# Routed sweep of a mixture-of-experts kernel: ScalarE's and VectorE's operations within a piece in another order, and the token transposes in other places

## The edit

ScalarE and VectorE split the next expert's weight parts 0 to 2 later among the blocks; VectorE splits part 2 after the first token group of the next piece and the last hidden block, and part D0 before the first sum rather than after it; the second sum stands before the first result. The first transpose of the next piece's tokens stands before the last block's products instead of after them, the third one after the first down half, and it is left out where the next piece has no third group (`passed_x` keeps its semaphore's count). For this TensorE reads the size of the next piece, and the lists of pieces are one entry longer (the hunks of the list's helper tiles, `numbers`, `piece_expert`, `piece_this` and `piece_less`, one element longer each, are left out here).

```diff
...
@@ -1434,11 +1434,14 @@
 
                 for b in range(NI):
                     silu(b)
+                    if b == NI - 2:
+                        hi(2)
+                    if b == NI - 1:
+                        act.wait_ge(u_mm, p * NI + NI)
+                        x_hi(p + 1, 0)
                     h_hi(b)
-                    if b % 2 == 1 and b < NI - 1:
-                        hi(b // 2)
-                act.wait_ge(u_mm, p * NI + NI)
-                x_hi(p + 1, 0)
+                    if b == 2 or b == 4:
+                        hi(b // 2 - 1)
                 hi(NQ - 1)
                 for g in range(1, GROUPS):
                     x_hi(p + 1, g)
@@ -1513,13 +1516,17 @@
 
                 for b in range(NI):
                     h_mul(b)
+                    if b == NI - 1:
+                        x_lo(p + 1, 0)
                     h_lo(b)
-                    if b % 2 == 1 and b < NI - 1:
-                        lo(b // 2)
-                x_lo(p + 1, 0)
+                    if b == 2 or b == 4:
+                        lo(b // 2 - 1)
+                lo(2)
+                x_lo(p + 1, 1)
                 lo(NQ - 1)
-                for g in range(1, GROUPS):
-                    x_lo(p + 1, g)
+                x_lo(p + 1, 2)
+                lo(D0)
+
                 def absent():
                     dve.sem_inc(z_done[2], 1)
                     dve.sem_inc(zm_done[2], 1)
@@ -1530,9 +1537,8 @@
                     result(2)
 
                 total(0)
-                lo(D0)
+                total(1)
                 result(0)
-                total(1)
                 result(1)
                 third(dve, n, last, absent)
                 lo(D1)
@@ -1551,6 +1557,10 @@
                 for kb in range(KD):
                     mm = pe.transpose(psX[:, kb, :], xg[g][:, kb * P:(kb + 1) * P], ident[:])
                 mm.then_inc(turned_x, 1)
+
+            def passed_x(p, g):
+                pe.wait_ge(xlo, p * GROUPS + g)
+                pe.sem_inc(turned_x, 1)
 
             pe.wait_ge(back_done, 1)
             for n in range(STEP):
@@ -1580,6 +1590,8 @@
                     up(b, 0, psG, g_mm)
                     pe.wait_ge(h_done, p * NI + b + 1)
                     up(b, 1, psU, u_mm)
+                    if b == NI - 2:
+                        turn_x(p + 1, 0)
 
             def down(half, g):
                 q = D0 + half
@@ -1597,7 +1609,6 @@
                     n = pe.value_load(listed[0:1, 1, bass.ds(p, 1)], min_val=LEAST, max_val=MOST_UNITS)
                     pe.wait_ge(xlo, (p + 1) * GROUPS)
                     by_size(pe, n, lambda size: up_part(p, e, size))
-                    turn_x(p + 1, 0)
                     pe.wait_ge(wlo_done[D0], e + 1)
                     pe.wait_ge(hlo, p * NI + KH)
                     pe.wait_ge(z_done[0], p + 1)
@@ -1605,9 +1616,10 @@
                     turn_x(p + 1, 1)
                     pe.wait_ge(z_done[1], p + 1)
                     down(0, 1).then_inc(d0_mm, 1)
-                    turn_x(p + 1, 2)
                     pe.wait_ge(z_done[2], p + 1)
                     third(pe, n, lambda: down(0, 2).then_inc(d0_mm, 1), lambda: pe.sem_inc(d0_mm, 1))
+                    ahead = pe.value_load(listed[0:1, 1, bass.ds(p + 1, 1)], min_val=LEAST, max_val=MOST_UNITS)
+                    third(pe, ahead, lambda: turn_x(p + 1, 2), lambda: passed_x(p + 1, 2))
                     pe.wait_ge(wlo_done[D1], e + 1)
                     pe.wait_ge(hlo, p * NI + NI)
                     for g in range(2):
@@ -1630,7 +1642,7 @@
         token = k.sb("token", [P, z.NT], I32)
         plan = k.sb("plan", [P, 5, z.E])
         orders = k.sb("orders", [1, 5, z.E], I32)
-        listed = k.sb("listed", [1, 2, z.E + z.MOST], I32)
+        listed = k.sb("listed", [1, 2, z.E + z.MOST + 1], I32)
         transposed = k.ctx.enter_context(ExitStack())
         xT = [transposed.enter_context(nc.sbuf_tensor(f"xT{j}", [P, 2, z.KD, CHUNK], F32R)) for j in range(2)]
         with nc.sbuf_tensor("onehot", [P, z.NT, z.E], BF16) as onehot:
```

More of the change, by code:

```diff
@@ L779, in recurrence_sweep @@
         b2row = k.sb("b2row", [1, D])
-        numbers = k.sb("numbers", [1, z.E + z.MOST])
+        numbers = k.sb("numbers", [1, z.E + z.MOST + 1])
         last_place = k.sb("last_place", [1, z.E])
         less = k.sb("less", [1, z.E])
-        piece_expert = k.sb("piece_expert", [1, z.E + z.MOST])
-        piece_this = k.sb("piece_this", [1, z.E + z.MOST])
-        piece_less = k.sb("piece_less", [1, z.E + z.MOST])
+        piece_expert = k.sb("piece_expert", [1, z.E + z.MOST + 1])
+        piece_this = k.sb("piece_this", [1, z.E + z.MOST + 1])
+        piece_less = k.sb("piece_less", [1, z.E + z.MOST + 1])
         spare = k.sb("raw_spare", [P, TILES, D])
@@ L877, in _ @@
             pool.memset(tiny[:], TINY).then_inc(rows_set, 1)
-            pool.iota(numbers[:], [[1, z.E + z.MOST]], base=0, channel_multiplier=0,
+            pool.iota(numbers[:], [[1, z.E + z.MOST + 1]], base=0, channel_multiplier=0,
                       allow_small_or_imprecise_dtypes=True).then_inc(rows_set, 1)
```

## The computation

```python
# x: 8 x 1024 tokens of D = 512; E = 32 experts, I = 1024
logits = x @ gate_w
topk_ids = jnp.argmax(logits, axis=-1)
scores = jax.nn.sigmoid(jnp.max(logits, axis=-1))[:, None]
xs = x * scores
order = jnp.argsort(topk_ids)
sorted_x = xs[order]
g = ragged_dot(sorted_x, routed_gate_w, tokens_per_expert)
u = ragged_dot(sorted_x, routed_up_w, tokens_per_expert)
d = ragged_dot(silu(g) * u, routed_down_w, tokens_per_expert)
return (shared_out + d[inv])
...
x = x + s * silu(moe(xn))     # s: the recurrence's output
```

## Baseline

| | before |
|---|---|
| time, median of 3 runs | 4125.41 us (4124.67 to 4127.57) |
| profiled execution: its own time, its span | 4126.54 us, 4124.8 us |
| mean granted TensorE clock | 0.983 |
| PE busy (matmul) | 3911.6 us (95%) |
| DVE busy | 2089.6 us (51%) |
| ACT busy | 2017.3 us (49%) |
| POOL busy | 817.3 us (20%) |

### Its profile

One profiled execution on the slowest core, in us unless ns is written; L12 is line 12 of the kernel. 1 busy time (PEld: TensorE's weight loads), 2 busy tenths in 40 slices (PEclk: granted clock), 3 DMA queues, 4 the chain that ended last, 5 costly groups with the idle time before them and its releaser, 6 DMA issues. The chain is left out here.

```text
span 4124.8 us, 57312 instructions
## 1 busy us (share of the span) xinstructions
PE 3911.6 (95%) x19650; PEld 3317.9 (80%) x19651; DVE 2089.6 (51%) x3048; ACT 2017.3 (49%) x2696; POOL 817.3 (20%) x840
## 2 busy tenths in 40 slices
PE   7999999999989999999999999689998999899997
PEld 6888888888767788888888888579887888888887
DVE  4232323232446655555555555466666666666664
ACT  3222222222156666767667666444545455445443
POOL 2010111111023100000000000233434334344333
PEclk9999999999999999999999999799999999999999
DMA  4121121211130001100001000565666667666663
GB/s 162 64 82 71 76 76 74 79 71 71 41 92 31 31 31 49 43 31 31 31 31 58 34 31 10 172 213 197 218 209 238 209 214 241 214 211 232 223 215 118
DMA packets 271956, 466.40 MB, mean 113 GB/s; under 512 B 23306, under 2 KB 171403, under 8 KB 268052
## 3 DMA queue, kind: packets, MB, share of 16 engines
q1 hardware_dynamic: 234276, 346.48, 24.5%
q0 software_dynamic: 37616, 119.08, 8.2%
HBM read 364.73 MB, written 102.99 MB: 113 GB/s over the span
## 5 line engine op out<-in xcount | busy, mean ns | idle before, releaser
L87 PE MATMUL gate<-xT,w_hi 128*128 128x512 f32 x1536 | 601.2, 391 | 1.8 <-DVE b2all L990 1.8
L88 PE MATMUL gate<-xT,w_hi 128*128 128x512 f32 x1536 | 601.2, 391 | 0.0
L89 PE MATMUL gate<-xT,w_lo 128*128 128x512 f32 x1536 | 599.4, 390 | 0.0
L1288 DVE TENSOR_TENSOR wlo<-raw,whi 128x2048 fp32r<-128x2048 f32 x192 | 439.8, 2291 | 175.1 <-ACT whi L1284 145.2
L529 DVE TENSOR_TENSOR h_act<-h_act,psU 128x512 f32<-128x512 f32 x128 | 87.9, 687 | 682.2 <-PE psU L89 682.0
L1589 PE MATMUL tY<-whi,thT 128*128 128x512 f32 x1264 | 427.7, 408 | 0.0
L1284 ACT ACTIVATE whi<-raw 128x2048 fp32r<-128x2048 f32 x192 | 365.2, 1902 | 61.0 <-PE tY L1589 30.1
L87 PE MATMUL tG<-txT,whi 128*128 128x256 f32 (+2 forms) x1024 | 309.7, 302 | 47.5 <-ACT tsg L1413 36.0
L87 PEld LDWEIGHTS gate<-xT,w_hi 128*128 128x128 f32 x1536 | 288.9, 188 | 66.7 <-DVE b2all L990 3.4
L89 PEld LDWEIGHTS gate<-xT,w_lo 128*128 128x128 f32 x1536 | 289.2, 188 | 62.0
L88 PEld LDWEIGHTS gate<-xT,w_hi 128*128 128x128 f32 x1536 | 288.9, 188 | 60.2
(11 more groups left out here) (210 smaller groups left out, 8923.5 us busy)
## 6 DMA issues: line engine op xcount, KB each, us to landing
raw<-in_L_ffn_routed_gate_w SPq DMA_DIRECT2D x128, 512.0 KB
raw<-in_L_ffn_routed_up_w SPq DMA_DIRECT2D x128, 512.0 KB
raw<-in_L_ffn_routed_down_w SPq DMA_DIRECT2D x128, 512.0 KB
xT_dram<-xT SPq DMA_DIRECT2D x16, 2048.0 KB
xT<-xT_dram SPq DMA_DIRECT2D x14, 2048.0 KB
x_in<-in_L_attn_x SPq DMA_DIRECT2D x16, 1024.0 KB
xs_dram<-x_in SPq DMA_DIRECT2D x16, 1024.0 KB
ss_dram<-y_sb SPq DMA_DIRECT2D x64, 256.0 KB, 2.0
```

What stands on the lines that cost most here:

```text
L87: pe.matmul(out, w[0], x[0], start=start, stop=False)
L88: pe.matmul(out, w[0], x[1], start=False, stop=False)
L89: return pe.matmul(out, w[1], x[0], start=False, stop=stop)
L1288: dve.tensor_tensor(wlo[q][:], raw[q % RING][:], whi[q][:], ALU.subtract).then_inc(wlo_done[q], 1)
```

## Expected

TensorE was taken to set the routed sweep's time, with 99.1 us of idle time from three releasers. Savings of 45 + 17 + 6 + 7 = 75 us gave 4050 us, range 4022 to 4088.

## Timing with the edit

The edit saved 3.1% of the run time.

The changed kernel takes 3997.53 us (3996.07 to 3999.25), against 4126.34 us before: a ratio of 0.9688, with a 95% interval of 0.9671 to 0.9705, or 129 us less.

The account below looks back on a forecast made before the run.

Parts of the forecast that it names:

- Transposes: Routed sweep, TensorE waiting for VectorE's subtractions between token transposes: some 45 of 53.7 us expected back.
- Gate products waiting on silu: Routed sweep, silu held behind the previous piece's last weight split: reached about 1 us sooner or half that, some 17 of 30.8 us.
- Up products waiting on h: Routed sweep, TensorE's up products: weight splits one block later let h catch up, about 6 of 14.6 us.
- Third transposes left out: Where the next piece has no third group: 17 pieces save at most 0.66 us each, say 7 us.
- The new load and branch hide: TensorE's reading of the next piece's size: should hide behind queued matmuls, as at piece starts; no cost counted.
- Rival: the last weight part is loaded too late: Third split ends about 5 us later; if that load is on the path, 160 us lost, 4210 us; slower 0.05.

## Review

### Why the mechanism was right and the sum too small

The kernel went from 4126 to 3998 us, 129 us less, where the prediction had 75 us less. The main cause is the one it named: VectorE and ScalarE no longer do a 2.3 us weight split ahead of the short operations on which TensorE waits. With their new order alone, and TensorE's program as before, the kernel took 4008 us, 92% of the gain; with TensorE's new places of the transposes alone it took 4107 us.

- *Transposes: 45 of 53.7 us of waits come back.* Right; 48.0 us came back. It is the subtractions' place that does it: with them put back behind the splits and everything else changed, the kernel took 56 us more, with 51.6 us of waits on them. The early first transpose and the late third one were not needed for it: with the new order and all transposes in their old places, no wait of a transpose on a subtraction was recorded after 2700 us.
- *Gate products waiting on silu: 17 of 30.8 us.* Too small; 25.4 us came back. The prediction counted about 1 us a piece for the split that had stood between the two sums. In the two-group piece of the trace the first silu ended 7.7 us after the next piece's first product began (3117.41 to 3125.10 us) and ends 5.6 us after it now (3086.60 to 3092.23 us), 2.1 us sooner. About 1.6 us of it comes from VectorE's order, since the first result no longer stands ahead of the second sum either: the second sum began 1.8 us after that product before and begins 0.2 us after it now. About 0.5 us is a shorter pause of ScalarE before it loads its silu table (0.97 against 0.48 us), whose cause is not shown. With the weight split and the second sum put back where they were, and nothing else, the waits for silu were 29.7 us and the time 33 us longer; the two were not put back one by one. The product and the silu before, then after (start us, length us):

```profile
3117.41 0.28 PE L87 MATMUL tG<-txT,whi 128*128 128x256 f32 x1
...
3124.61 0.49 ACT L1413 ACTIVATE tsg<-tG 128x384 f32<-128x384 f32 x1
```

```profile
3086.60 0.28 PE L87 MATMUL tG<-txT,whi 128*128 128x256 f32 x1
...
3091.74 0.49 ACT L1413 ACTIVATE tsg<-tG 128x384 f32<-128x384 f32 x1
```

- *Up products waiting on h, VectorE's hidden product: 6 of 14.6 us.* Too small; 12.1 us came back. With the weight splits alone put back after blocks 1, 3 and 5 the waits for h were 19.8 us and those for the transposes 22.1 us, and the kernel took 36 us more. The prediction missed that a split late in the blocks also delays VectorE's work on the last ones and thereby the tokens' first subtraction.
- *Third transposes left out: 17 times, 7 us.* Right in size: 16 times, 6.6 us at 0.41 us each, as one transpose's four matmuls take in the timeline before the next matmul starts.
- *The new load and branch hide.* Right: waits of down products for which no releaser is seen were 2.4 us in all in the kernel after, and none were recorded with the new order alone, which has neither the load nor the branch.
- *Rival: the last weight part is loaded too late.* It did not happen: after 2700 us ScalarE waited 0.2 us in all for the down weights.

So far the recorded waits and the left-out transposes give 85.5 + 6.6 = 92 us. The step that failed is the sum itself: silu and h together were put at 23 us and gave 37.5 us, and the sum took the idle time shown as all that a stop costs. The busy time of TensorE in the routed sweep also fell by 43.6 us, 37 us more than the transposes explain. Two terms make up some 34 us of this, and neither stood in the prediction; the other 3.5 us are the products that the kernel after has done before 2700 us. Both are measured in the same way over the whole routed sweep: the distance from the start of one matmul to the start of the next, less the median distance for that kind and shape, less what is shown as idle.

- The clock. In the kernel before, the granted clock fell to 0.5, that is 1.2 of 2.4 GHz, for 44.4 us of the routed sweep from 2700 us to 30 us before the end; in the one after, never. At half clock down matmuls followed each other in 0.42 us instead of 0.23 us, and the difference counts as busy; all such stretches together hid 21 us before, and nothing after. That stops cause the falls is shown: the changed kernel with nothing but one more stop a piece (31 waits, 72.4 us) had 41.0 us at 0.5 again. The Trainium skill, page "TensorE: Matmul & The Clock Gate", section "What's actually happening", says that half rate is the default and activity lifts it. The traces agree, with down matmuls 0.42 us apart after a 2.52 us stop and 0.23 us apart otherwise.
- Stopping and starting again. At one stop of the kernel before, two matmuls take 0.79 us from the start of the one before it to the start of the second one behind it (3033.20 to 3033.99 us), where 0.29 us is usual. Of the 0.50 us lost, 0.23 us is shown as idle, so 0.27 us is hidden in busy time. Over the routed sweep, outside the half-clock stretches, the stops of the kernel before hid 23.5 us and those of the kernel after 10.3 us, 13 us less, about 0.25 us a stop in both (98 and 42 stops); the traces of the six experiments give 0.23 to 0.26 us a stop. No run changed this cost by itself. The Trainium skill, page "Perfetto Trace Analysis", section "Tensor Engine Instruction (MATMUL, LD_WEIGHTS)", says that a matmul's end is estimated from its size and not observed. The 0.23 us shown beside 0.50 us lost agrees. The rows of that one stop:

```profile
3033.05 0.31 PE L88 MATMUL tU<-txT,whi 128*128 128x320 f32 x1
3033.20 0.31 PE L89 MATMUL tU<-txT,wlo 128*128 128x320 f32 x1
3033.74 0.41 PE L87 MATMUL tG<-txT,whi 128*128 128x320 f32 x1 [0.23 <-ACT tsg L1413]
3033.99 0.30 PE L88 MATMUL tG<-txT,whi 128*128 128x320 f32 x1
```

### What to carry to other kernels

Where one engine sets the time and others feed it in a fixed order, put the short operations it waits for ahead of the long ones that nobody waits for yet; here that alone was worth about 120 us, and moving the waiting engine's own instructions as well about 11 us more, of which some 7 us are the transposes left out. When pricing waits of a nearly full TensorE, count more than the idle time shown: the busy time behind each stop holds its restart and the matmuls at half clock, here 34 us on top of 85. Reading the period of a piece between two marks that occur once in it (43.5 against 35.9 us) shows the whole cost at once.

### What the runs showed of the hardware

Stops of TensorE that are short beside the work around them were enough to lower its clock: in the kernel before the longest wait for a transpose was 2.5 us, and the granted clock fell to 0.5 thirteen times in the routed sweep (44.4 us); with one stop a piece put into the changed kernel, 2.3 us in the mean and 3.1 us at most, it fell eleven times (41.0 us). Not every stop did it. With the weight splits of parts 0 to 2 put back there were 32 waits for h and 16 for transposes, of 1.4 us at most, and no fall behind any of them: the only fall came with a stop of 3.1 us that happens once, at about 2732 us. With the split of D0 and the second sum put back there were 26 waits for silu of 1.9 us at most, and three falls beside the one at that single stop. In the kernel after, that single stop was 3.5 us long, and the clock did not fall.

A stop also cost busy time without a fall of the clock: in all eight traces 0.23 to 0.26 us a stop, as the start-to-start distances of the matmuls show, on top of the idle time shown.
